# First cross-attention: rows ahead of the plan, the gate early and inverted on ScalarE, products as 64x64 pieces; with half-wise layer norms and finer releases elsewhere

### What is the reference?

```python
    x = x + _L0_xattn_ref(_layernorm(x, axis=-1), ctx_2048, mask_BxS2_bk0, ...)
    x = x + _L0_attn_ref(_layernorm(x, axis=-1), ...)
    x = x + _L0_ffn_ref(_layernorm(x, axis=-1), ...)
    x = x + _L1_xattn_ref(_layernorm(x, axis=-1), ctx_2048, ...)
    x = x + _L1_attn_ref(_layernorm(x, axis=-1), ...)
    x = x + _L1_ffn_ref(_layernorm(x, axis=-1), ...)

def _L0_xattn_ref(hidden_states, memory_tokens, memory_mask, norm_w, wq, wk, wv, wo, wg):
    # 16 heads of 16, EPS = 1e-6
    x = rmsnorm(hidden_states, norm_w)
    q = (x @ wq.T).reshape(B, L, NH, HD)
    k = (memory_tokens @ wk.T).reshape(B, M, NH, HD)
    v = (memory_tokens @ wv.T).reshape(B, M, NH, HD)
    attn = jnp.einsum('blhd,bmhd->bhlm', q, k) * scale
    attn = jnp.where(memory_mask[:, None, None, :], attn, -jnp.inf)
    attn = jax.nn.softmax(attn, axis=-1)
    attn = jnp.nan_to_num(attn, nan=0.0)
    out = jnp.einsum('bhlm,bmhd->blhd', attn, v).reshape(B, L, C)
    out = out @ wo.T
    gate = jax.nn.sigmoid(x @ wg.T)
    return gate * out
```

### What was edited?

The first stage is rearranged. The two norms of the rows become one (the mean square after the layer norm is worked out from the variance, in the scale and bias of Ln), and rows are centred and transposed in between the steps of the plan. The gate is projected ahead of the loop, and inverted after it on ScalarE by Ln and Exp. The values become the weights of the matmul with the exponentials: each head has 16 columns of values and 16 of ones, against the 64 columns of its own queries, so that the products come out turned; ScalarE copies them to SBUF, TensorE transposes them back in the next pass, and VectorE adds them one tile later. The mask by own head goes, and the fold works in 64x64 pieces and by halves of the batches, with copy, projection and gated add by halves too. In SyncE's loop the order of the waits and transfers of a tile was bias, values' context, keys' context, and is now keys' context, values' context, bias. In all stages the statistics go by halves and the transposed rows are copied to xnT row tile by row tile, by ScalarE and VectorE in turn. In self-attention, the experts and the second cross-attention a matmul group reports by halves or row tiles where it reported once.

```diff
...
-        v0 = sb("v0", [P, G0, 2 * HD0 + 1])
+        v0 = sb("v0", [P, G0, 2, 2 * HD0])
...
-        o_run = sb("o_run", [P, B, G0, 2 * HD0 + 1])
+        o_run = sb("o_run", [P, B, DC, 4, HD0 + 1])
...
             sp.dma_start(x[:], xd).then_inc(x_loaded, 16)
             sp.dma_start(cst[:], a["const"]).then_inc(consts_loaded, 16)
-            sp.dma_start(w0[:], a["w0"]).then_inc(w0_loaded, 16)
+            sp.dma_start(w0[:, 0:4], a["w0"][:, 0:4]).then_inc(w0_loaded, 16)
             sp.dma_start(normw[:], a["norm_w"]).then_inc(w0_loaded, 16)
+            wo = a["w0"].rearrange("(q h j) w c d -> h q j w (c d)", q=4, h=2)
+            for u in range(2):
+                sp.dma_start(w0[u * S:(u + 1) * S, 4].rearrange("p c d -> p (c d)"), wo[u, :, :, 4]).then_inc(wo_loaded, 16)
 
...
                 with sp.Fori(0, n_tiles) as i:
                     n_next = tile(i + 1)
                     n_last = tile(i + 2)
+                    sp.wait_ge(k0_projected, i + 2)
+                    load_ctx(n_last, ctx_k, ctx_k_loaded)
+                    sp.wait_ge(v0_projected, i + 1)
+                    load_ctx(n_next, ctx_v, ctx_v_loaded)
                     sp.wait_ge(scored, i + 1)
                     load_bias(n_next)
-                    sp.wait_ge(v0_projected, i + 1)
-                    load_ctx(n_next, ctx_v, ctx_v_loaded)
-                    sp.wait_ge(k0_projected, i + 2)
-                    load_ctx(n_last, ctx_k, ctx_k_loaded)
...
+            def turn_rows(stage, i):
+                pe.wait_ge(xn_ready, TT * LN_AT[stage] + i + 1)
+                for c in range(DC):
+                    mm = pe.transpose(turned_bank(i)[:, c, :], xn[:, i, c * P:(c + 1) * P], ident)
+                mm.then_inc(xn_turned, 1)
+
+            def rows_placed(stage):
+                pe.wait_ge(xnT_act, TT // 2 * (LN_AT[stage] + 1))
+                pe.wait_ge(xnT_dve, TT // 2 * (LN_AT[stage] + 1))
...
-            def plan_tiles():
+                rows_placed(stage)
+
+            def begin():
 
                 pe.wait_ge(any_ready, 1)
-                pe.matmul(bank[0][0:NT, 0:1], const("before")[0:NT, 0:NT], tile_any[0:NT, :], start=True, stop=True)\
+                pe.matmul(bank[6][0:NT, 0:1], const("before")[0:NT, 0:NT], tile_any[0:NT, :], start=True, stop=True)\
                   .then_inc(any_turned, 1)
+                turn_rows(1, 0)
+                turn_rows(1, 1)
                 pe.wait_ge(tile_hot_ready, 1)
                 for k in range(2):
-                    pe.matmul(bank[1][0:1, k * PLAN:(k + 1) * PLAN], const("tile")[0:NT, k:k + 1], tile_hot[0:NT, :],
+                    pe.matmul(bank[7][0:1, k * PLAN:(k + 1) * PLAN], const("tile")[0:NT, k:k + 1], tile_hot[0:NT, :],
                               start=True, stop=True)
-                pe.matmul(bank[1][0:1, COUNT_AT:COUNT_AT + 1], tile_any[0:NT, :], tile_any[0:NT, :], start=True, stop=True)\
+                pe.matmul(bank[7][0:1, COUNT_AT:COUNT_AT + 1], tile_any[0:NT, :], tile_any[0:NT, :], start=True, stop=True)\
                   .then_inc(plan_turned, 1)
+                turn_rows(1, 2)
+                turn_rows(1, 3)
+                rows_placed(1)
...
                 pe.wait_ge(w0_loaded, 32)
                 for m in range(DC):
                     for c in range(DC):
-                        mm = pe.matmul(bank[2 + m], w0[:, 0, c, m * P:(m + 1) * P], xnT[:, c, :],
+                        mm = pe.matmul(bank[6 + m], w0[:, 0, c, m * P:(m + 1) * P], xnT[:, c, :],
                                        start=(c == 0), stop=(c == DC - 1))
                 mm.then_inc(q0_projected, 1)
+                for i in range(TT):
+                    for c in range(DC):
+                        mm = pe.matmul(bank[2 + i // 2][:, i % 2 * D:(i % 2 + 1) * D], xnT[:, c, tokens(i)], w0[:, 1, c, :],
+                                       start=(c == 0), stop=(c == DC - 1))
+                mm.then_inc(gate_projected, 1)
+                pe.wait_ge(plan_ready, 1)
                 n_tiles = pe.value_load(plan[0:1, COUNT_AT:COUNT_AT + 1], min_val=1, max_val=NT)
 
...
                 scores(0)
                 project_values(0)
                 project_keys(1)
+                pe.wait_ge(gate_exp, 1)
+
+                def turn_products(i):
+                    pe.wait_ge(o_cols_ready, i + 1)
+                    for m in range(DC):
+                        mm = pe.transpose(bank[2][:, m * P:(m + 1) * P], o_cols[:, m * P:(m + 1) * P], ident)
+                    mm.then_inc(o_turned, 1)
+
                 with pe.Fori(0, n_tiles) as i:
                     scores(i + 1)
                     for m in range(DC):
                         pe.wait_ge(exped, 2 * i + m + 1)
-                        if m == 1:
+                        if m == 0:
                             pe.wait_ge(o_added, i + 1)
+                        else:
+                            pe.wait_ge(o_cols_ready, i + 1)
                         for g in range(4):
                             mm = pe.transpose(bank[2 + m][:, g * P:(g + 1) * P], probs0[:, 4 * m + g, :], ident)
                         mm.then_inc(turned, 1)
                     project_keys(i + 2)
+                    pe.wait_ge(pT_act, 2 * i + 1)
+                    turn_products(i)
                     project_values(i + 1)
                     pe.wait_ge(pT_act, 2 * i + 2)
-                    for g in range(G0):
-                        w = 2 * HD0 + 1
-                        mm = pe.matmul(bank[3][:, g * w:(g + 1) * w], probs0T[:, g, :], v0[:, g, :], start=True, stop=True)
+                    for m in range(DC):
+                        for h in range(2):
+                            for q in range(4):
+                                g = q * DC + m
+                                mm = pe.matmul(bank[3][q * QR:(q + 1) * QR, (2 * m + h) * S:(2 * m + h + 1) * S], v0[:, g, h, :],
+                                               probs0T[:, g, h * S:(h + 1) * S], start=True, stop=True, skip_group_check=True)
                     mm.then_inc(attended, 1)
+                pe.wait_ge(pT_act, 2 * n_tiles)
+                pe.wait_ge(o_added, n_tiles + 1)
                 pe.wait_ge(k0_ready, n_tiles + 2)
-                for i in range(TT):
-                    if i == 2:
-                        pe.wait_ge(o_added, n_tiles + 1)
-                    for c in range(DC):
-                        mm = pe.matmul(bank[2 + i // 2][:, i % 2 * D:(i % 2 + 1) * D], xnT[:, c, i * P:(i + 1) * P], w0[:, 1, c, :],
-                                       start=(c == 0), stop=(c == DC - 1))
-                mm.then_inc(gate_projected, 1)
-                for b in range(B):
-                    if b % (B // 2) == 0:
-                        pe.wait_ge(o_norm_ready, 2 * b // B + 1)
-                    for c in range(DC):
-
-                        mm = pe.matmul(bank[c][:, b * S:(b + 1) * S],
-                                       o_norm[:, b, c, :, :].rearrange("p q j -> p (q j)"), const("fold"),
-                                       start=True, stop=True)
-                mm.then_inc(o_folded, 1)
-                pe.wait_ge(gate_exp, 1)
-                pe.wait_ge(o0T_ready, 2)
-                for i in range(TT):
-                    for c in range(DC):
-                        mm = pe.matmul(bank[4 + i][:, 0:D], o0T[:, c, i * P:(i + 1) * P], w0[:, 4, c, :],
-                                       start=(c == 0), stop=(c == DC - 1))
-                mm.then_inc(out0_projected, 1)
+                turn_products(n_tiles)
+                for h in range(2):
+                    pe.wait_ge(o_norm_ready, h + 1)
+                    for m in range(DC):
+                        for k in range(B // 2):
+                            for u in range(2):
+                                own = slice(u * S, (u + 1) * S)
+                                at = (m * B // 2 + k) * S
+                                mm = pe.matmul(bank[h][own, at:at + S], o_norm[own, h * B // 2 + k, m, :, :].rearrange("p q j -> p (q j)"),
+                                               const("fold")[own, :], start=True, stop=True, skip_group_check=True)
+                    mm.then_inc(o_folded, 1)
+                pe.wait_ge(wo_loaded, 32)
+                for h in range(2):
+                    pe.wait_ge(o0T_ready, h + 1)
+                    for i in (2 * h, 2 * h + 1):
+                        for c in range(DC):
+                            mm = pe.matmul(bank[4 + i][:, 0:D], o0T[:, c, tokens(i)], w0[:, 4, c, :],
+                                           start=(c == 0), stop=(c == DC - 1))
+                    mm.then_inc(out0_projected, 1)
...
-                        mm.then_inc(a_out, 1)
+                                if u == 1 and t % 2 == 1:
+                                    mm.then_inc(a_out, 1)
...
                     mm = pe.matmul(bank[4 + 2 * (k % 2) + t // 2][:, (t % 2) * D:(t % 2 + 1) * D],
```

(245 more changed lines are left out.)

35 lines of the change are left out of this document (14 added, 21 removed).

### What did one profiled run look like?

The page is one execution under the profiler, slowest core; times in us unless marked ns, Lnnn a source line. Parts: engine busy times, 40 slices in busy tenths (PEclk is TensorE's granted clock), DMA queues, the critical chain, the costliest instruction groups (busy, mean ns, idle before and its releaser), DMA issues.

```text
span 1011.6 us, 26788 instructions
## 1 busy us (share of the span) xinstructions
PE 926.7 (92%) x11104; PEld 636.3 (63%) x11104; DVE 424.0 (42%) x910; ACT 430.6 (43%) x749; POOL 34.2 (3%) x56
## 2 busy tenths in 40 slices
PE   3899998799999799799999999999999995769997
PEld 1899998476777555356666666666666664545554
DVE  4577668444453534422323232323232322434534
ACT  1566662222232212355565555566566563322110
POOL 0111110000000000000000000000000000300000
PEclk9999998799999889989999999999999998778999
DMA  3222222012112003132323233333242313000321
GB/s 110 53 58 58 58 58 95 1 42 83 41 41 88 0 24 122 21 70 44 78 54 76 62 75 65 75 65 75 53 85 47 72 21 101 1 1 32 94 62 36
DMA packets 57522, 58.16 MB, mean 57 GB/s; under 512 B 13148, under 2 KB 53596, under 8 KB 56284
## 3 DMA queue, kind: packets, MB, share of 16 engines
q1 hardware_dynamic: 57436, 56.87, 23.7%
HBM read 41.81 MB, written 0.52 MB: 42 GB/s over the span
## 4 chain that ended last, share of the span: by engine, by line
PE 79%; ACT 6%; DVE 5%; DMA 4%; issue 2%; SPq 2%; POOL 0%; DVEq 0%; POOLq 0%; ACTq 0%
PE banks L912 10%; PE banks L782 9%; PE banks L859 8%; PE banks L880 6%; PE banks L927 6%; PE banks L729 6%; PE banks L789 4%; PE banks L691 4%; DMA qaT<-r_heads 4%; ACT wa L1260 3%; PE banks L766 3%; PE banks L747 3%; PE banks L684 3%; PE banks L638 2%; PE banks L647 2%
## 5 line engine op out<-in xcount | busy, mean ns | idle before, releaser
L1260 ACT ACTIVATE wa<-banks 128x1024 f32<-128x1024 f32 x192 | 186.2, 1022 | 134.7 <-PE banks L912 134.7
L912 PE MATMUL banks<-q1bd,k1n 32*128 32x256 f32 (+1 forms) x1664 | 120.6, 404 | 11.5 <-ACT wa L1260 6.0
L880 PE MATMUL banks<-w,big 128*32 128x256 f32 x1664 | 109.3, 381 | 0.0
L859 PE MATMUL banks<-big,w 128*32 128x384 f32 (+1 forms) x1024 | 103.4, 523 | 0.0
L927 PE MATMUL banks<-wa,big 128*32 128x128 f32 x3072 | 101.5, 273 | 0.0
L912 PEld LDWEIGHTS banks<-q1bd,k1n 32*128 32x128 f32 (+1 forms) x1664 | 74.9, 182 | 36.2 <-ACT wa L1260 14.1
L927 PEld LDWEIGHTS banks<-wa,big 128*32 128x32 f32 x3072 | 87.5, 110 | 15.3 <-issue 1.0
L782 PE MATMUL banks<-xnT,wgu 128*128 128x512 f32 (+1 forms) x200 | 92.6, 617 | 0.0
L880 PEld LDWEIGHTS banks<-w,big 128*32 128x32 f32 x1664 | 50.0, 110 | 58.7 <-issue 38.0
L1614 DVE COPY big<-banks 128x256 f32<-128x256 f32 x100 | 42.4, 424 | 100.5 <-PE banks L880 99.7
L782 PEld LDWEIGHTS banks<-xnT,wgu 128*128 128x128 f32 (+1 forms) x200 | 37.7, 190 | 46.7 <-issue 46.1
(11 more groups left out here) (250 smaller groups left out, 1228.5 us busy)
## 6 DMA issues: line engine op xcount, KB each, us to landing
big<-in_ctxT SPq DMA_DIRECT2D x24, 384.0 KB, 4.3
qaT<-r_heads SPq DMA_DIRECT2D x96, 96.0 KB, 3.2
wa<-in_wa SPq DMA_DIRECT2D x8, 1024.0 KB, 4.9
wgu<-in_gu SPq DMA_DIRECT2D x17, 256.0 KB, 2.7
big<-in_ctxT SPq DMA_DIRECT2D x8, 512.0 KB, 4.7
qaT<-r_heads SPq DMA_DIRECT2D x32, 128.0 KB, 3.9
ctx_k<-in_ctxT SPq DMA_DIRECT2D x27, 128.0 KB, 2.1
ctx_v<-in_ctxT SPq DMA_DIRECT2D x26, 128.0 KB, 2.0
```

The source lines that it names most:

```text
L859: mm = pe.matmul(key_bank(n, m)[own, 0:w], w1[:, 1, c, m * P + q * QR:m * P + (q + 1) * QR], ctxc[j][:, :, c, :], start=(c == 0), stop=(c ...
L880: mm = pe.matmul(value_bank(b, t)[own], ctxc[j][:, t - CHUNK[j], c, own], w1[:, 2, c, :], start=(c == 0), stop=(c == DC - 1), skip_group_c ...
L912: mm = pe.matmul(bank[4 + q][0:keys, m * 256:(m + 1) * 256], k1n[j % 2][own, m, o:o + keys], q1bd[u][own, m, :, :].rearrange("p h q -> p ( ...
L1260: act.activation(p1_half(t, m)[0:keys, :], pair[2 + m][0:keys, :], ACT.Exp, scale=HD1 ** -0.5).then_inc(p1_ready, 1)
```

### What were the times without the change?

| | |
|---|---|
| time, median of 3 runs | 1012.12 us (1011.58 to 1012.14) |
| profiled execution: its own time, span | 1013.47 us, 1011.6 us |
| busy in the span: PE, PEld, DVE, ACT, POOL | 926.7, 636.3, 424.0, 430.6, 34.2 us |
| first chained matmul of the q projection (L629) | at 19.88 us |
| first matmul of the scores of the first tile (L660) | at 27.96 us |
| add of the last tile's products (L1531) | at 161.44 us |
| first chained matmul of self-attention's projections (L729) | at 188.13 us |
| the stretch between the last two: chain | division, own-head mask and fold to 171.99, out projection 173.25 to 179.38, x added by 182.14, layer norm to 188.13 |
| granted clock from 29 to 156 us, from 165 to 190 us | 1.00, 0.62 to 0.63 of full speed |

### What did the forecast say?

TensorE was taken to pace the first stage's loop, with scores waiting for the late bias. 1012 + 58 (54 wait, 4 late landing) - 22 (gains outside the loop) = 1048 us; predicted 1047 us, range 1028 to 1068.

### Did it help?

Slower: a run takes 8.5% more time than it did.

| | before | after |
|---|---|---|
| time, median | 1012.13 us (1011.58 to 1016.8) | 1100.45 us (1093.66 to 1103.82) |
| ratio, 95% interval | | 1.0853, 1.0787 to 1.092: slower |
| span of the profiled execution | 1011.6 us | 1095.9 us |
| first bias matmul of the scores | 27.96 | 21.35 |
| add of the last tile's products | 161.44 | 262.29 |

The loop is 107.4 us longer. All the rest is shorter: 6.6 us up to the first scores, 9.6 us between the last add and self-attention (26.7 before, 17.1 after), and 7.0 us from there to the end (823.5 before, 816.5 after). 107.4 - 23.2 makes the 84.3 us between the spans.

What follows compares the result with a forecast made beforehand.

Steps and rivals of the forecast that it cites:

- the bias would be the last thing the scores wait for: First stage's loop: the bias, issued 0.73 us after the value projection, lands 2.8 us later; only then, after 3.5 us, scores start.
- A pass at full clock: First stage's loop: 3.8 us to the end of the values plus 3.5 us to the next scores, 7.3 us.
- For the wait 54 us: First stage's loop: each pass 2.15 us longer through the late bias, costing 54 us over 25 passes.
- 4 more for a transfer that may land late: First stage's loop: 4 us added because the bias may land somewhat later right behind another transfer.
- full speed is what I take: First stage's loop: TensorE assumed at full clock although it idles in each pass; no time added for a lower clock.
- a falling clock: First stage's loop: if TensorE's clock falls in the idle time of each pass, the kernel gets slower still; no size given.
- The gains outside the loop: About 4 us at the start, 10 between last add and self-attention, 8 in later layer norms and half releases; 22 subtracted.
- The strongest way to the other side: First stage's loop: bias lands in time, TensorE's pass shrinks, same gains elsewhere, about 971 us; faster was given 0.09.
- The 4.4 us pass: First stage's loop, if the bias lands in time: smaller products shrink TensorE's pass to about 4.4 us, from 5.16.

### Why was the prediction wrong, though it named the wait rightly?

The main cause: the change issues the bias transfer last of three in SyncE's loop, behind a wait for the value projection. It lands 2.7 us after its issue, and TensorE, which had finished everything else of the pass, waits about 2.8 us for it in each of 25 passes (71.6 us in all). With these pauses the granted clock is 0.72 over the loop, where it was 1.00, and the work between them stretches. The loop grew from 133.5 to 240.9 us; the wait and the clock have about half of that each. With the bias issued first again the changed kernel took 986.68 us instead of 1100.45, and the kernel before, given only the new order of the three transfers, with the bias last, took 1099.11 instead of 1014.09.

Step by step:

- That the bias would be the last thing the scores wait for, and for how long, held. A pass at full clock had been put at 7.3 us; with the wait filled by matmuls that nothing reads, so that the clock stayed at 0.99, it took 7.1 us. For the wait 54 us had been reckoned, with 4 more for a transfer that may land late; the filled kernel's loop was 53.5 us longer than that of the kernel before. That the two agree so closely is in part luck: the passes themselves give 25 times 1.99, or 50 us, and the remainder is an early slow pass and the unread matmuls at the loop's end. The transfer did not land late behind another (2.7 us), so the 4 us were not needed. (The terms add up to 1048 us where the forecast says 1047; nothing hangs on this.)
- The step that failed is "full speed is what I take". The prediction named a falling clock as a way to get slower still, gave it no term, and ended its range at 1068 us. The term is 53.9 us, as large as the wait (nearer 58, with the remainder just named put to the clock): the loop took 240.9 us with the pauses idle and 187.0 with them filled. The eight transposes show it, 1.97 us for 1.09. The rows to price it by stood in the trace of the kernel before: from 165 to 190 us, between the loop and self-attention, TensorE had pauses and the granted clock was 0.62 to 0.63. The out projection, 16 matmul records in the trace, took 6.13 us there, where four records of the same shape took 0.87 us in the loop at full clock. A pass in which TensorE idles 2.8 of 7.3 us should have had a term for half speed. Its upper bound, an estimate, is the doubling of the 3.8 us of work ahead of the bias's issue, 95 us in 25 passes.
- The clock feeds back only in part. At half clock the work before the bias's issue is itself longer, and the wait behind it stays 2.8 us, as the wait is counted from the end of the value projection. That is why a slow pass takes 10.05 us where one at full clock takes 7.1; the mean is 9.3. With the new order put alone into the kernel before, whose products take longer, 1.9 us of a pass were idle in the mean and the clock was 0.81. The Trainium skill's page "TensorE: Matmul & The Clock Gate", section "HAM oscillation — how this bites in real kernels", tells of a loop whose transfer waits let the clock fall anew in each tile, and advises to restructure the loop so that TensorE stays at full clock. It puts the waits of its loop at about 3 to 5 us. The trace agrees in kind, with 0.72 in the idle loop and 0.99 in the filled one, and shows it for shorter waits, of 2.8 us.
- The gains outside the loop were put at 22 us (4 at the start, 10 behind the loop, 8 later) and came to 23.2 (6.6, 9.6, 7.0). The last of these is not clear of noise: the same later stages took 816.5, 815.4 and 822.0 us in three kernels with the change, and 823.5 and 822.7 us in two without it. The start was undersized: the rows are normed and transposed while the first weights are still on their way, and the first projection, at 11.12 us where it was at 19.88, now follows the landing of the last weight transfer at 9.85.
- The strongest way to the other side, a bias that lands in time and 971 us, did not happen. With the bias issued first the kernel took 986.68 us. The 4.4 us pass had left out two things: with the old order the keys' context comes late by some tenths of a us (5.1 us a pass), and even with it on time, by an order of bias, keys' context, values' context, the pass is 4.76 us. That order took 983.43 us, 0.971 of the kernel before (0.9664 to 0.9756), with a loop of 124.3 us where the kernel before has 133.5.

What stays open: why passes of 8.5 to 8.8 us and of 10.0 to 10.2 us take turns in the changed kernel was not taken apart, and whether a second bias buffer would do as well as issuing first was not tried.

### What carries over to other kernels?

In a queue of transfers that one engine issues in order, each transfer inherits the waits of all those ahead of it: a transfer whose buffer comes free early, and that the next pass needs first, goes first. When a loop paced by TensorE gets a wait, price the work of the pass at half clock too: here the clock cost as much as the wait itself (53.9 and 53.5 us). A gain in one engine's work shows only as far as the next transfer lets it, so after shortening a pass look at the issue times of all its transfers again.

### What did the runs show of the hardware?

With a pause of 2.8 us in each pass the granted clock was 0.72 over 232 us, with pauses of 1.9 us in the mean it was 0.81 over 107 us, and with pauses of 0.4 us, the added matmuls in the rest of the wait, it was 0.99. It fell in the work behind a pause: in a pass that began at 36.78 us it was 0.93 for the first 1.8 us and 0.55 in the 3.4 us after. A bias row of 256 bytes read from one partition and spread to 128 (32 KB) landed in 2.7 us in the changed kernel, longer than 128 KB of context from memory (2.0 us), and its place behind other transfers did not change that (2.8 us where it was issued first, in the kernel before). The products as 16 matmuls of 128x32 weights against 64 columns (x32 in the trace) took 0.65 us, where eight of 128x128 weights against 33 columns (x16) took 1.87 us.
